# A two-layer graph network on one core: expert outputs scattered per chunk and read back in rows

**Trace summary.** The page is one execution under the profiler, slowest core; times in us unless marked ns, Lnnn a source line. Parts: engine busy times, 40 slices in busy tenths (PEclk is TensorE's granted clock), DMA queues, the critical chain, the costliest instruction groups (busy, mean ns, idle before and its releaser), DMA issues. The chain is left out here.

```text
span 7306.3 us, 87370 instructions
## 1 busy us (share of the span) xinstructions
PE 5257.3 (72%) x25217; PEld 3666.9 (50%) x25217; DVE 5148.3 (70%) x11724; ACT 1896.9 (26%) x4599; POOL 3426.4 (47%) x3444
## 2 busy tenths in 40 slices
PE   5887773555555555542989978888899899984992
PEld 2446662333333443331664434444778777873661
DVE  6767777888888877767647768777776776764333
ACT  0334442222222332222414401000222222222220
POOL 0000006777777777760000066666677777755005
PEclk8999996777777777776989989999899999985996
DMA  2100004454555555553713333223333333352223
GB/s 87 41 30 1 1 4 117 124 123 123 125 126 126 134 132 129 131 105 104 217 34 130 133 100 87 84 84 90 89 96 97 97 100 95 99 121 96 63 64 120
DMA packets 368589, 704.52 MB, mean 96 GB/s; under 512 B 62713, under 2 KB 231946, under 8 KB 361099
## 3 DMA queue, kind: packets, MB, share of 16 engines
q0 software_dynamic: 164352, 455.61, 24.7%
q1 hardware_dynamic: 203765, 243.32, 10.0%
HBM read 546.83 MB, written 151.87 MB: 96 GB/s over the span
## 5 line engine op out<-in xcount | busy, mean ns | idle before, releaser
L2091 POOL DMA_INDIRECT ag_rows<-table,row_src x1612 | 1591.5, 987 | 1643.7 <-POOLq L2977 934.0
L1160 POOL DMA_INDIRECT at_rows<-table,row_dst x1612 | 1634.4, 1014 | 490.9 <-issue 446.8
L1326 PE MATMUL at_p_a<-at_rows,at_hot 128*125 128x264 f32 x3224 | 1131.8, 509 | 1004.8 <-issue 972.5
L1326 PEld LDWEIGHTS at_p_a<-at_rows,at_hot 128*125 128x125 f32 x3224 | 705.0, 244 | 1192.4 <-issue 1052.9
L1289 DVE TENSOR_TENSOR acc<-acc,at_p_a 125x264 f32 x1612 | 687.4, 426 | 244.2 <-PE at_p_a L1326 101.0
L2201 DVE TENSOR_TENSOR mo_prod<-mo_far,mo_twice 125x256 f32<-125x256 f32 x1600 | 580.2, 419 | 51.2 <-issue 44.7
L2463 PE MATMUL mo_p_e<-ag_rows,ag_hot 128*125 128x256 f32 x1612 | 466.0, 413 | 168.4 <-DVE acc L2300 97.8
L1112 POOL PARTITION_ALL_REDUCE sb_top<-sb_top x1 | 0.4, 397 | 1108.5 <-DVE sb_top L1083 1108.5
L1276 DVE TENSOR_TENSOR at_rows<-at_rows 128x1024 f32<-128x1024 f32 x496 | 496.7, 1022 | 21.9 <-ACT at_rows L1208 21.6
L2300 DVE TENSOR_TENSOR acc<-acc,mo_p_e 125x256 f32 x806 | 336.9, 418 | 240.4 <-PE mo_p_e L2463 93.4
L2463 PE MATMUL mo_p_m<-ag_rows,ag_hot 128*125 128x256 f32 x1612 | 468.8, 415 | 48.1 <-DVE acc L2300 47.0
(11 more groups left out here) (516 smaller groups left out, 9594.9 us busy)
## 6 DMA issues: line engine op xcount, KB each, us to landing
at_wide<-node_t SPq DMA_DIRECT2D x124, 406.2 KB
moe_in<-ones SPq DMA_DIRECT2D x8, 6272.0 KB, 47.2
table<-rt_row SPq DMA_DIRECT2D x50, 1000.0 KB
at_rows<-table,row_dst POOLq DMA_INDIRECT x1612
ag_rows<-table,row_src POOLq DMA_INDIRECT x1612, 2.8
acc<-moe_in SPq DMA_DIRECT2D x105, 128.0 KB, 2.1
moe_out<-acc SPq DMA_DIRECT2D x105, 128.0 KB, 1.7
table<-row SPq DMA_DIRECT2D x50, 128.9 KB
```

The costliest lines, as they stand in the source:

```text
L1160: pool.indirect_dma_start(out=rows[n % 3][:, g, :], out_offset=None, in_=m.table0, in_offset=bass.IndirectOffsetOnAxis(ap=row_i[:, n * G + ...
L1326: pe.matmul(p_a[k % BANKS][0:P, 0:TW], hot[n % 2][:, g, :], rows[n % 3][:, g, :], start=True, stop=True).then_inc(s_agg, 1)
L2091: pool.indirect_dma_start(out=rows[:, i % RING, j, :], out_offset=None, in_=m.table1, in_offset=bass.IndirectOffsetOnAxis(ap=row_i[:, 2 * ...
```

**Starting point.**

| | us |
|---|---|
| median of 3 runs | 7322.94 (7316.89 to 7328.35) |
| profiled execution: its own time | 7308.07 |
| profiled execution: span | 7306.3 |
| PE busy | 5257.3 (72%) |
| DVE busy | 5148.3 (70%) |
| POOL busy | 3426.4 (47%) |
| ACT busy | 1896.9 (26%) |

**Computes.**

```python
def _L1_ffn_ref(x, gate_w, gate_b, W1, b1, W2, b2):
    xf = x.reshape(-1, Dd)
    probs = jax.nn.softmax(xf @ gate_w + gate_b, axis=-1)
    top2_vals, top2_idx = jax.lax.top_k(probs, 2)
    cw = jnp.zeros((N, Ee), dtype=xf.dtype).at[jnp.arange(N)[:, None], top2_idx].add(top2_vals)
    def step(acc, params):
        w1, bb1, w2, bb2, we = params
        h = jax.nn.gelu(xf @ w1 + bb1, approximate=False)
        return (acc + we[:, None] * (h @ w2 + bb2), None)
    out, _ = jax.lax.scan(step, jnp.zeros_like(xf), (W1, b1, W2, b2, cw.T))
    return out
...
x = x + _L1_ffn_ref(_layernorm(x, axis=-1), ...)
```

**Modification.**

- A row in `moe_in` has 257 floats: the 257th holds the row's number, n for the copy to the first expert and 6250 + n for the second, less a constant. GpSimd adds 6250 to the numbers of a group when its first copies have landed, then sends the second copies.
- VectorE makes a column of integers from the numbers of each loaded chunk. After each chunk GpSimd scatters its result by these numbers: first results in order of nodes, then second results, then a place for unused rows.
- After the last chunk SyncE reads both results back, 5 rows to a partition in one run of 5 KB, in 20 DMAs; gathers and their places are gone. The rows come into the space of the chunks and of W1 and W2.
- The outputs leave by two queues, SyncE's and ScalarE's.
- The fill, now zeros from a wide tile, is issued in the first stage, after the node rows are written there. The fill of spare rows of `moe_out` goes.
- The accumulator `acc1` of the stage ahead has a stride of 257 floats.

```diff
+SW = C + 1
+BLANK = 7 * SW
@@ sorts_and_rows, SyncE and GpSimd
-                    sp.dma_start(m.moe_out[MC * LANES:, :].rearrange("(p a) (h c) -> p (a h) c", p=LANES, h=2),
-                                 m.ones[:, :].unsqueeze(1).broadcast_to((128, 6, 128))).then_inc(s_fill, 16)
...
                     sp.wait_ge(s_pad, 16)
+                    sp.wait_ge(s_zeros, 1)
+                    for e in range(NE):
+                        sp.dma_start(m.moe_in[CAP * e:CAP * e + CAP, :].rearrange("(p a) c -> p (a c)", p=LANES)
+                                     .rearrange("p (s e) -> p s e", s=7),
+                                     blank[:, :].unsqueeze(1).broadcast_to((128, 7, BLANK))).then_inc(s_blank[e], 16)
                     yield
                 weave(plan, sort=sort_work(), rows=row_work())
                 sp.wait_ge(s_node_t, 1)
+                for e in range(NE):
+                    sp.wait_ge(s_blank[e], 16)
...
+            @block.gpsimd
+            def _(pool):
+                pool.wait_ge(s_sc, NT)
+                pool.memset(blank[:, :], 0.0).then_inc(s_zeros, 1)
@@ slice_weights
-            @block.sync
-            def _(sp):
-                for e in range(NE):
-                    sp.dma_start(m.moe_in[CAP * e:CAP * e + CAP, :].rearrange("(p a) (h c) -> p (a h) c", p=LANES, h=2),
-                                 m.ones[:, :].unsqueeze(1).broadcast_to((128, 2 * CAP // LANES, 128))).then_inc(s_fill, 16)
-                sp.wait_ge(s_fill, 16 * NE)
@@ experts, SyncE
-                for c in range(MC + LA):
+                for c in range(MC):
...
                         if c >= RX:
-                            sp.wait_ge(s_tc, c - RX + 1)
+                            sp.wait_ge(s_xtc, c - RX + 1)
                         sp.dma_start(xs[:, c % RX, :], m.moe_in[bass.ds(starts[c % MG], LANES), :]).then_inc(s_xs[c % RX], 16)
-                    if c >= LA:
-                        k = c - LA
-                        sp.wait_ge(s_ys, k + 1)
-                        sp.dma_start(m.moe_out[LANES * k:LANES * k + LANES, :], ys[:, k % RY, :]).then_inc(s_st[k % RY], 16)
-                for k in range(NT // 5):
+                sp.wait_ge(s_ys, MC)
+                for r in range(RY):
+                    sp.wait_ge(s_st[r], 16 * ((MC - 1 - r) // RY + 1))
+                for g in range(NT // BT):
+                    for k in range(2):
+                        sp.dma_start(back[g][:, k, :, :], m.moe_out[N * k:N * k + N, :]
+                                     .rearrange("(p t) c -> p t c", p=P)[:, BT * g:BT * g + BT, :]).then_inc(s_back[g], 16)
+                for k in range(1, NT // 5, 2):
                     sp.wait_ge(s_fin, 5 * k + 5)
                     sp.dma_start(out.rearrange("(t p) c -> p t c", p=P)[:, 5 * k:5 * k + 5, :],
                                  m.x[:, 5 * k:5 * k + 5, :]).then_inc(s_out, 16)
@@ experts, ScalarE
+                for k in range(0, NT // 5, 2):
+                    act.wait_ge(s_fin, 5 * k + 5)
+                    act.dma_start(out.rearrange("(t p) c -> p t c", p=P)[:, 5 * k:5 * k + 5, :],
+                                  m.x[:, 5 * k:5 * k + 5, :]).then_inc(s_out, 16)
@@ experts, GpSimd
+                pool.iota(space[:, :, C], [[1, NT]], base=-FAR_ID, channel_multiplier=NT,
+                          allow_small_or_imprecise_dtypes=True).then_inc(s_tri, 1)
-                for n in range(NT):
-                    if n % GT == 0:
-                        pool.wait_ge(s_xn, half * (n // GT + 1))
-                        pool.wait_ge(s_in, n // GT + 1)
-                    for k in range(2):
+                def send(g, k):
+                    for n in range(GT * g, GT * g + GT):
                         pool.indirect_dma_start(out=m.moe_in, out_offset=bass.IndirectOffsetOnAxis(ap=place_in[:, k, n:n + 1], axis=0),
-                                                in_=space[:, n, :], in_offset=None).then_inc(s_scat, 16)
-                pool.wait_ge(s_place, 2)
-                for r in range(RY):
-                    pool.wait_ge(s_st[r], 16 * ((MC - 1 - r) // RY + 1))
-                for n in range(NT):
-                    r = n % RING_G
-                    if n >= RING_G:
-                        pool.wait_ge(s_fin, n - RING_G + 1)
-                    for k in range(2):
-                        pool.indirect_dma_start(out=back[:, r, k, :], out_offset=None, in_=m.moe_out,
-                                                in_offset=bass.IndirectOffsetOnAxis(ap=place[:, k, n:n + 1], axis=0)
-                                                ).then_inc(s_back[r], 16)
+                                                in_=space[:, n, :], in_offset=None).then_inc(s_scat[k][g], 16)
+                def second(g):
+                    ids = space[:, GT * g:GT * g + GT, C]
+                    pool.wait_ge(s_scat[0][g], 16 * GT)
+                    pool.tensor_scalar(ids, ids, float(N), None, ALU.add).then_inc(s_ids, 1)
+                    pool.wait_ge(s_ids, g + 1)
+                    send(g, 1)
+                for g in range(groups):
+                    pool.wait_ge(s_xn, half * (g + 1))
+                    pool.wait_ge(s_in, g + 1)
+                    send(g, 0)
+                    second(g)
+                for c in range(MC):
+                    pool.wait_ge(s_ys, c + 1)
+                    pool.indirect_dma_start(out=m.moe_out,
+                                            out_offset=bass.IndirectOffsetOnAxis(ap=id_i[:, c % IDS:c % IDS + 1], axis=0),
+                                            in_=ys[:, c % RY, :], in_offset=None).then_inc(s_st[c % RY], 16)
@@ experts, VectorE
+                    at = c % IDS
+                    dve.tensor_scalar(id_i[:, at:at + 1], xs[:, c % RX, C:C + 1], float(FAR_ID), id_top[:, c:c + 1], ALU.add, ALU.min)
                     dve.tensor_copy(xtc[c % 2][:, :, :].rearrange("p c n -> p (c n)"), p_t[c % 2][:, 0:2 * LANES]).then_inc(s_xtc, 1)
...
                 for n in range(NT):
-                    r = n % RING_G
-                    dve.wait_ge(s_back[r], 32 * (n // RING_G + 1))
+                    g, t = divmod(n, BT)
+                    first_row, second_row = back[g][:, 0, t, :], back[g][:, 1, t, :]
+                    dve.wait_ge(s_back[g], 32)
@@ program
-        m.moe_in = nc.dram_tensor("moe_in", (NE * CAP + 3 * LANES, C), F32).ap()
-        m.moe_out = nc.dram_tensor("moe_out", ((MC + 3) * LANES, C), F32).ap()
+        m.moe_in = nc.dram_tensor("moe_in", (NE * CAP + 3 * LANES, SW), F32).ap()
+        m.moe_out = nc.dram_tensor("moe_out", (2 * N + MC * LANES, C), F32).ap()
-            acc = hold("acc1", [128, NT, C], F32)
-            relational_mix(nc, m, a, row_src, node_src, acc)
-            experts(nc, m, a, acc, row_src, node_src, out)
+            space = hold("acc1", [128, NT, SW], F32)
+            relational_mix(nc, m, a, row_src, node_src, space[:, :, 0:C])
+            experts(nc, m, a, space, row_src, node_src, out)
```

More of the change, by code:

```diff
@@ L304, in sorts_and_rows @@
         plan = early_plan()
+        blank = sb("blank", [128, BLANK], F32)
+        s_blank = [sem(f"mi_s_blank{e}") for e in range(NE)]
+        s_zeros = sem("mi_s_zeros")
         def sums_of(dve, rows_of, six_of, small_of, s_out_var):
@@ L383, in _ @@
                 sp.wait_ge(s_node_t, 1)
+                for e in range(NE):
+                    sp.wait_ge(s_blank[e], 16)
                 sp.dma_start(m.node_t.rearrange("(p e) -> p e", p=128), keys[0][:, FS // 2:FS].bitcast(BF16)).then_inc(s_fill, 16)
                 sp.wait_ge(s_kept, 16)
-                sp.wait_ge(s_fill, 32)
+                sp.wait_ge(s_fill, 16)
+            @block.gpsimd
+            def _(pool):
+                pool.wait_ge(s_sc, NT)
+                pool.memset(blank[:, :], 0.0).then_inc(s_zeros, 1)
             @block.vector
@@ L1502, in slice_weights @@
         s_zero = sem("sl_s_zero")
-        s_fill = sem("sl_s_fill")
         with m.block() as block:
-            @block.sync
-            def _(sp):
-                for e in range(NE):
-                    sp.dma_start(m.moe_in[CAP * e:CAP * e + CAP, :].rearrange("(p a) (h c) -> p (a h) c", p=LANES, h=2),
-                                 m.ones[:, :].unsqueeze(1).broadcast_to((128, 2 * CAP // LANES, 128))).then_inc(s_fill, 16)
-                sp.wait_ge(s_fill, 16 * NE)
             @block.scalar
@@ L2480 @@
 CAP = -(-N // LANES) * LANES
-RX, RY, LA = 8, 6, 5
+RX, RY = 8, 6
 BIAS_AT = RX + RY
 HID_AT = BIAS_AT + 2 * NE
-BACK_AT = HID_AT + 4
-RING_G = (NT - BACK_AT) // 2
+FAR_ID = 2 * N + MC * LANES
+IDS = 16
+BT = 5
 def experts(nc, m, a, space, spare, spare_half, out):
@@ L2497, in experts @@
         b_g = sb("ex_b_g", [P, NE], F32)
[L2498 to L2502, removed]
+        xn = space[0:P, :, 0:C]
+        xs, ys = space[:, 0:RX, :], space[:, RX:RX + RY, 0:C]
+        flat = space[:, :, :].rearrange("p t c -> p (t c)")
```

(54 more changed lines are left out.)

**After the run.** Change in run time: +0.36%.

The changed kernel takes 7347.39 us (median of 7 runs, 7334.71 to 7360.46), the kernel before 7320.62 us beside it (7 runs, 7314.19 to 7328.35): a ratio of 1.0036, with a 95% interval of 1.0024 to 1.0048. It is slower by about 27 us, where 48 us less were forecast. The profiled execution took 7334.71 us (span 7332.4; before 7306.3).

What follows compares the result with a forecast made beforehand. GpSimd was taken to bound the scatter, TensorE the chunks, and GpSimd-issued gathers to fill most of the 140 us end. Gaining 63 us there, less 15 for waits, gave 48 us less: 7275 us, range 7250 to 7307.

Steps and rivals of the forecast that it cites:

- The gathers leave the end, and a scatter of each chunk's result, issued by GpSimd, costs nothing before the last chunk: Chunks: each scatter fits into TensorE's 4.2 us per chunk, GpSimd being idle; about 4 us after, the last has landed.
- 12.8 MB read and 6.4 MB written at the 290 GB/s of the fill, 66 us, and an end of 77 us: End after the last chunk: 4 us landing, 66 us transfers, about 7 us rest; some 77 for 140 us, gaining 63.
- The 7 us for the last additions and the last output: Kernel's end: the last additions and output add about 7 us to the 66 us of reading and writing.
- 15 us more for the scatter into the regions, since each of five groups waits until its first copies have landed: Scatter into regions: each group waits 2.4 us for GpSimd's first copies, then renumbers; about 3 us each, 15 in all.
- The fill is neutral in its new place: First stage: DMA at 1 GB/s for some 500 us has room for its 180 us; TensorE was at 100% beside the old place.
- The way to the other side: rows of 1028 bytes that scatter at half the pace: Scatter into regions: strongest counter-case; at half the pace it costs 129 us more and the kernel ends near 7400 us.

**Why the prediction was wrong.**

In what follows, the end is the time from VectorE's last addition of an expert chunk to the end of the kernel, and the share is the mean busy share of the 16 DMA engines.

Forecast were 48 us less, measured 27 us more. The main cause of the measured outcome: the results come back, and the outputs leave, in transfers of 125 partitions, and these keep 0.32 of the 16 DMA engines busy, about five of them: five packets, at times six, are under way at any moment. So 19.2 MB took 153 us at 126 GB/s on average, and the end of the kernel grew from 139.9 to 155.8 us instead of shrinking. With nothing but the reads widened to 128 partitions sixteen packets and more were under way, the share went to 1.02 while the reads ran and the end to 90.3 us, and the kernel from 0.4% slower than before to 0.6% faster (7272.8 us; both by the medians). With the outputs cut into 112 and 13 partitions as well, the end was 60.5 us and the kernel 0.92% faster (7248.8 us). With the reads on two queues, still of 125 partitions, nothing was gained: an end of 157.0 us at a share of 0.32.

The Trainium skill states the rule, on its page "DMA: Bandwidth & Descriptors", in the section "Why a DMA increments its semaphore by 16 and not by 1": for transfers issued by SyncE or ScalarE, the number of engines is the largest number up to 16 that divides the size of the slowest dimension on both sides, and the lowest-numbered ones are taken. By that, 125 partitions get 5 engines, 112 and 128 get 16, 13 get 13, and both queues use the same five. The traces agree: a share of 0.32 and five packets at a time with 125 partitions from one queue or two, 1.02 and sixteen with 128. Which engines they were, no view here shows.

Step by step:

- *The gathers leave the end, and a scatter of each chunk's result, issued by GpSimd, costs nothing before the last chunk.* Right. From the last scatter into the regions to the end of the last chunk it took 457.9 us, before 457.5, with TensorE busy for 431 of 438 us and GpSimd for 99 us beside it. The last result had landed 2.7 us after the last chunk; 4 were allowed.
- *12.8 MB read and 6.4 MB written at the 290 GB/s of the fill, 66 us, and an end of 77 us.* This is the step that failed, by 79 us: the end took 156. The 290 GB/s came from the fill of the unused rows, a transfer out of a tile of 128 partitions, and was carried over to transfers of 125 as if a rate belonged to the memory. The kernel before held the better row. While it loads two arrays of keys and then `x`, 6.4 MB, all into 125 partitions, its windows read (stretch in us, length, busy time of PE, PEld, DVE, ACT and POOL, granted clock, DMA share, GB/s):

```profile
40.00:60.00 20.00, 20.00 (x100) 8.94 (x99) 14.20 (x25) 0.00 (x0) 0.00 (x0) 1.00 0.33 127
60.00:80.00 20.00, 18.37 (x97) 8.03 (x95) 14.31 (x29) 0.00 (x0) 0.00 (x0) 1.00 0.34 121
```

  19.2 MB at 121 to 127 GB/s are 151 to 159 us, close to the 153 that the reads and outputs took. The 7 us for the last additions and the last output became 36, from the landing of the last read to the end, 30 of them outputs alone at 117 GB/s. The gathers that the change removed did not have this limit: with them the end of the kernel before had 140 GB/s at a share of 0.45, and at times 16 packets at once, so the change traded a wide path with a slow issue for a narrow path with a quick one.
- *15 us more for the scatter into the regions, since each of five groups waits until its first copies have landed.* Right in mechanism, a little large: 12 us, of which 10.0 are the five waits.
- *The fill is neutral in its new place.* Right. It was through in about 130 us (180 were allowed), in a stage whose end did not move: GpSimd's idle time up to the next stage is 491.8 + 614.5 us with 1.9 us of work between them, before 1108.5 in one piece. In its old place, from 3400 to 3600 us, TensorE is busy for 176.9 of 200 us without it and was for 176.1 with it, so nothing came back there either:

```profile
3400.00:3600.00 200.00, 176.08 (x716) 111.43 (x717) 119.30 (x217) 78.71 (x150) 0.00 (x0) 0.93 0.88 250
...
3400.00:3600.00 200.00, 176.94 (x717) 111.77 (x718) 118.99 (x216) 78.72 (x150) 0.00 (x0) 0.93 0.01 3
```

- *The way to the other side: rows of 1028 bytes that scatter at half the pace.* It did not happen: 969 ns for an issue in place of 960. The kernel became slower by another way, which the forecast did not name.

So the rest of the sum was sound, and the one step decided. With reads of 128 partitions and outputs of 112 and 13, which the forecast had not in view, the end took 60.5 us in place of the 77 of the sum, and the kernel ended 67 us below the kernel before. There VectorE was busy for 9.2 of each 10 us beside a share of 1.02 until shortly before the end; which of the two set the time, no run shows.

**What to carry to other kernels.**

Before a DMA's time is taken from a rate, the rate has to come from a transfer with the same number of partitions and the same kind of issue; a DMA share that is flat at a fraction, here 0.32, while everything waits for bytes is a sign of engines left out, and a second queue did not bring them in. For a tile of 125 rows, try 128 partitions, or 112 and 13: here both together took the end from 155.8 to 60.5 us. And a queue whose issues take 5 us each is not therefore the limit: here the issues shrank to medians of 0.4 and 1.5 us when the transfers behind them became faster.

**What the runs showed of the hardware that was not expected.**

- A transfer's rate followed the number of its partitions in a jump, not in proportion: 125 partitions 131 GB/s with five packets at a time, 128 partitions 415 GB/s with sixteen, both mostly reads in runs of 5 KB from DRAM, and 196 ns for a packet in both.
- The length of the runs matters at the same share: the fill wrote 290 GB/s in runs of 512 bytes in its old place and 401 GB/s in runs of 7196 bytes in its new one, with the DMA share at 1.02 and 0.99. The median packet took 29 ns for 512 bytes, 46 ns for 1 KB, 196 ns for 5 KB and 278 ns for 7196 bytes; the 46 ns are the same for `x` read from DRAM as for outputs written there. In the end of the kernel this made 131 GB/s for the reads in 5 KB runs and 117 GB/s for the outputs in 1 KB runs, at shares of 0.32 and 0.33.
